# Cross-attention and a spectral product: the setup's products in native fp32, its scales from sums of magnitudes, the first keys placed by copies

## Chip, cores, metric

One NeuronCore of one Trainium2 chip runs the whole program. The metric is device time in microseconds; the kernel before takes 730.43 us (median of 3 runs, 730.19 to 730.58).

## The reference

x is [8, 1024, 512] float32, the context [8, 64, 512].

```python
n = layernorm(x)
q, k, v = n @ Wq.T + bq, ctx @ Wk.T + bk, ctx @ Wv.T + bv      # 16 heads of 32
x = x + softmax(q k.T / sqrt(32)) v @ Wo.T + bo
y = real(ifft(fft(layernorm(x)) @ w))                           # w complex, 512 x 512
x = x + y + bias
```

Both transforms and w are fixed for all rows, so the last product is layernorm(x) @ A, where A is a real 512 x 512 matrix that the kernel works out once, from w and a table of cosines and sines.

## The kernel before

The 8192 rows of x are 64 tiles of 128 rows, eight to a batch. Everything that a tile's products need is cut into a high and a low fp16 part, and a product is three fp16 products (high-high, high-low, low-high) that add up in PSUM. Parts are scaled by a power of two taken from the largest magnitude of the operand (the "gain"); the inverse goes into a factor that is applied when PSUM is read.

**The pipeline.** A tile goes through stages on five engines, and each engine works through *steps*. In step k TensorE does the scores of tile k-1, the queries of tile k+2, the values of k-3, the output projection of k-5 and the final product ("forward") of k-7, in this order (L1175). VectorE does, in step k, the statistics of tile k+7, the result of k-8, maximum and shift of the scores of k-1, then reading queries, attention output, the low parts, the residual of k-5 and its statistics (L952). ScalarE takes normalisations, exponentials and the high parts (L693), GpSimd (POOL) low parts, deviations, and the additions of bo and bias (L521), and SyncE (SP) issues all DMAs: loads of x, stores, and one transposing DMA for each of n1, q, the probabilities, o and n2 of a tile (L388). SyncE waits in its queue for what a DMA needs, so a transpose that isn't ready holds back all behind it. Every engine's order is written out by hand; steps -8 to 7 stand in the code one by one with the setup between them, batches 1 to 6 run in a loop, the last in plain code again.

**The setup** is woven into steps -8 to 7:
- the context is loaded by rows, turned on TensorE by four times four transposes (`turn`, L1032), and cut into two fp32r parts; so are Wk, Wv, the cosines and sines, the folded w and the spectra. fp32r is a rounded float32 that TensorE takes in one pass; each setup product is three of them (`key_products` L1037, `value_products` L1048, `spectrum` L1061, `matrix` L1076)
- VectorE finds peaks (`own_peak`, L769): a maximum of magnitudes over 128x2048 for Wq, keys, Wo, values and A. TensorE spreads each over the partitions (`share_peak`, L1090), and VectorE makes power, inverse and gain from it (`power`, `gain`)
- the keys are cut into two fp16 parts, and eight DMAs (`stack_keys`, L324) put them into `key_stack` in the layout that scores want; only after them `place_first_keys` (L676) copies batch 0 out, and the scores of tile 0 can start
- the values are cut for all batches at once and spread over `value_blocks` by four copies on ScalarE (`spread_high`) and four on VectorE (`spread_rest`)
- `spectrum(0..3)` stand as (0, 1) ahead of step 2 and (2, 3) ahead of step 3, `matrix(0..3)` as (0, 1) ahead of step 4 and (2, 3) ahead of step 5. Each pair of results is read by ScalarE (odd half) and VectorE (sum and difference) before the same banks are written again. A's peak is taken on VectorE; its gain comes after step 5, its low part (`matrix_rest`) after step 6. Forward of tile 0 (step 7) needs it.

Of the kernel before, what the change touches and what calls it, by code (L numbers as in the profile page):

```python
# [27 lines left out]
P = 128  # L28
# [5 lines left out]
TOP = 13  # L34
# [32 lines left out]
def xattn_ffn_kernel(nc, x, ctx, Wq, bq, Wk, bk, Wv, bv, Wo, bo, w_halves, w_middle, w_edge, bias, cos_sin, identity, out):  # L67
    B, S, D = x.shape
    KEYS = ctx.shape[1]
# [19 lines left out]
    with stack:  # L89
# [21 lines left out]
        peaks = sb("peaks", [P, 3, 8], F32)  # L111
        powers = sb("powers", [P, 8], F32)
        gains = sb("gains", [P, 3, 8], F32)
        factors = sb("factors", [P, 4], F32)
        minus_half = sb("minus_half", [P, 2], F32)
# [23 lines left out]
        sb("first_rows", [P, 4, TG, D], F32, early)  # L139
        ctx_raw = sb("ctx_raw", [P, C, D], F32, early)  # L140
        ahead = sb("ahead", [P, 2, 2, D], F32, early)
        turned = sb("turned", [P, 2, C, D], F32R, early)
        spectra = turned
        weight = sb("weight", [P, 2, C, D], F32R, early)
        weight_raw = sb("weight_raw", [P, C, D], F32, early)
        with nc.sbuf_tensor("plus", [P, 2, 2, D], F32) as plus:
            pass
        fold_low = sb("fold_low", [P, 2, 2, D], F32R, early)
        bv_rows = sb("bv_rows", [P, D], F32, early)
        sb("between", [P, D], F32, early)  # L150
        with nc.sbuf_tensor("mirror", [P, 2, 2, D], F32) as mirror:
            pass
        fold_high = sb("fold_high", [P, 2, 2, D], F32R, early)
        trig = sb("trig", [P, 2, 2, 2, HALF], F32R, early)
        sums = sb("sums", [P, 2, D], F32, early)
        odd = sb("odd", [P, 2, HALF], F32, early)
        early.close()
        folds = ahead[:].rearrange("p s y (n o) -> p s y n o", o=P)
        fold_parts = [whole[:].rearrange("p s y (n o) -> p s y n o", o=P) for whole in (fold_high, fold_low)]
# [24 lines left out]
        ctx_in, wk_in, wv_in, trig_in, ident_in = map(sem, ("ctx_in", "wk_in", "wv_in", "trig_in", "ident_in"))  # L184
        fold_in, middle_in, edge_in, wq_in, wo_in = map(sem, ("fold_in", "middle_in", "edge_in", "wq_in", "wo_in"))
        cols_in, bq_in, bv_in, rows_in = map(sem, ("cols_in", "bq_in", "bv_in", "rows_in"))

        turn_made, key_made, value_made, g_made, a_made = map(sem, ("turn_made", "key_made", "value_made", "g_made", "a_made"))
        turn_hi, turn_lo, key_kept, value_kept = map(sem, ("turn_hi", "turn_lo", "key_kept", "value_kept"))
        wk_hi, wk_lo, wv_hi, wv_lo = map(sem, ("wk_hi", "wk_lo", "wv_hi", "wv_lo"))  # L190
        wq_hi, wq_lo, wo_hi, wo_lo = map(sem, ("wq_hi", "wq_lo", "wo_hi", "wo_lo"))
        trig_hi, trig_lo, plus_made, minus_made, fold_made, cols_hi, cols_lo = map(
            sem, ("trig_hi", "trig_lo", "plus_made", "minus_made", "fold_made", "cols_hi", "cols_lo"))
        g_odd, g_sum, g_hi, g_lo, a_odd, a_sum = map(sem, ("g_odd", "g_sum", "g_hi", "g_lo", "a_odd", "a_sum"))
        peak_own, peak_all = ([sem(f"{name}_{col}") for col in range(7)] for name in ("peak_own", "peak_all"))
        chain, peak_taken = sem("chain"), sem("peak_taken")
        q_gain, k_gain, o_gain, v_gain, a_gain = map(sem, ("q_gain", "k_gain", "o_gain", "v_gain", "a_gain"))
        query_ready = sem("query_ready")
        kv_hi, kv_lo, keys_spread, values_spread = map(sem, ("kv_hi", "kv_lo", "keys_spread", "values_spread"))
# [67 lines left out]
        PQ, PB, PK, PV, PO, PA, PBIAS = range(7)  # L267
        SCORES, PROJ, FFN, QUERY = range(4)
        KEY_BANK = (4, 5, 6, 7)
        VALUE_BANK = (4, 5, 6, 7)  # L270
        SPECTRUM_BANK = (1, 2, 1, 2)
        MATRIX_BANK = (2, 3, 2, 3)
        SHARED = (PBIAS, PQ, PK, PO, PV, PA)

        def shared_peaks(col):

            return ps_spare[:, P * (col % 4):P * (col % 4) + P]
# [8 lines left out]
        def _(sp):  # L286
            for done in y_out:
                sp.sem_inc(done, 16)
            weight_rows = "(r p) f -> p r f"

            sp.dma_start(ctx_raw[:], ctx.rearrange("b k f -> (b k) f").rearrange(weight_rows, p=P)).then_inc(ctx_in, 16)
            sp.dma_start(ident[:], identity).then_inc(ident_in, 16)
            sp.dma_start(weight_raw[:], Wk.rearrange(weight_rows, p=P)).then_inc(wk_in, 16)
            sp.dma_start(wq_raw.rearrange("p (c n) -> p c n", c=C), Wq.rearrange(weight_rows, p=P)).then_inc(wq_in, 16)
            sp.dma_start(bq_rows[:], bq.partition_broadcast(P)).then_inc(bq_in, 16)
            sp.dma_start(bk_cols[:], bk).then_inc(cols_in, 16)

            def load_setup():

                sp.dma_start(sums[:].rearrange("p a n -> p (a n)"), cos_sin).then_inc(trig_in, 16)  # L300
# [3 lines left out]
                sp.dma_start(bv_rows[:], bv.partition_broadcast(P)).then_inc(bv_in, 16)  # L304
# [3 lines left out]
            def load_values():  # L308
                sp.wait_ge(wk_hi, 1)
                sp.wait_ge(wk_lo, 1)  # L310
                sp.dma_start(weight_raw[:], Wv.rearrange(weight_rows, p=P)).then_inc(wv_in, 16)

# [927 lines left out]
```

## Time and profile before

| | |
|---|---|
| median of 3 runs | 730.43 us |
| profiled execution: own time, span | 728.62 us, 726.8 us |
| mean granted TensorE clock | 0.974 |
| TensorE busy | 651.9 us (90%) |
| VectorE busy | 622.6 us (86%) |
| GpSimd busy | 592.8 us (82%) |
| ScalarE busy | 423.2 us (58%) |

The span is one execution from its first instruction to its last; around it lie 1.8 us. Positions are microseconds from the span's start. A matmul's duration includes its way through the array, so many in a row overlap and the spacing is less than a mean duration. The granted clock is 1.00 for TensorE's upper level, 2.4 GHz, and 0.50 for its lower, 1.2 GHz.

### The profile page before, as it was taken

Reading aid. Unit: us, or ns where it says so; the run is one execution under the profiler, and the core shown is the slowest. Engines: PE = TensorE matmul, PEld = TensorE weight load, DVE = VectorE, ACT = ScalarE, POOL = GpSimd, SP = SyncE. Lnnn points to the kernel's source line nnn. Section 1 sums busy time; section 2 is a strip of 40 time slices with the busy share of each in tenths; the row PEclk is TensorE's granted clock in tenths of the full one; section 3 lists DMA queues with packets and bytes.
Section 4 is the critical chain, followed back from the end, with each engine's and each line's share of the span. In section 5 each row is a group of like instructions: output and inputs, shape, how many; then the busy total and the mean of one; then the engine's idle time right before and its main releaser. Section 6 shows DMA issues by size and latency. Waiting matters only on the chain.

```text
span 726.8 us, 18240 instructions
## 1 busy us (share of the span) xinstructions
PE 651.9 (90%) x6108; PEld 337.9 (46%) x6108; DVE 622.6 (86%) x911; ACT 423.2 (58%) x562; POOL 592.8 (82%) x664
## 2 busy tenths in 40 slices
PE   3884887798999999999999999999999999999885
PEld 2552664344444444444444444444444444454432
DVE  4677889999889999989899998989898889899842
ACT  3535776665665666666666655666656666655510
POOL 3878885998787989899989998899989998974533
PEclk8897899999999999999999999999999999999988
DMA  8682677999999999999999999999999999999962
GB/s 324 228 209 67 111 155 150 176 212 213 204 225 218 226 214 213 213 222 221 221 208 222 218 212 220 214 222 217 221 213 214 214 219 185 204 195 191 192 107 87
DMA packets 418454, 145.26 MB, mean 200 GB/s; under 512 B 405106, under 2 KB 406770, under 8 KB 418164
## 3 DMA queue, kind: packets, MB, share of 16 engines
q1 hardware_dynamic: 418420, 144.83, 95.9%
q8 instruction: 19, 0.31, 0.2%
q14 instruction: 15, 0.12, 0.0%
HBM read 25.77 MB, written 16.78 MB: 59 GB/s over the span
## 4 chain that ended last, share of the span: by engine, by line
SPq 27%; DVE 20%; issue 15%; DMA 12%; PE 11%; POOL 9%; ACT 3%; DVEq 1%; POOLq 0%; ACTq 0%
DMA rows<-in_x_dram 8%; SPq L385 7%; SPq L371 4%; SPq L345 4%; SPq L378 4%; DVE most L893 4%; SPq L339 4%; PE ps_proj L1149 4%; PE ps_ffn L1160 4%; DVE o_parts L755 3%; POOL n_parts L422 3%; PE ps_q L1124 3%; DMA n2T<-n_parts 2%; DVE rows L878 2%; DVE rows L941 1%
## 5 line engine op out<-in xcount | busy, mean ns | idle before, releaser
L1160 PE MATMUL ps_ffn<-ffn,n2T 128*128 128x512 f16 x768 | 178.7, 383 | 25.6 <-DMA n2T<-n_parts 24.0
L1149 PE MATMUL ps_proj<-WoT,oT 128*128 128x512 f16 x768 | 178.8, 383 | 8.8 <-DMA oT<-o_parts 8.7
L1124 PE MATMUL ps_q<-WqT,n1T 128*128 128x512 f16 x768 | 180.0, 385 | 4.9 <-DVE WqT L791 2.9
L422 POOL TENSOR_TENSOR n_parts<-n,n_parts 128x512 f16<-128x512 f32 x128 | 155.7, 1233 | 32.7 <-ACT n_parts L552 32.7
L661 ACT ACTIVATE prob<-shifted,factors 128x1024 f32<-128x1024 f32 x64 | 73.6, 1150 | 177.9 <-DVE shifted L899 177.9
L1160 PEld LDWEIGHTS ps_ffn<-ffn,n2T 128*128 128x128 f16 x768 | 71.1, 98 | 130.9 <-DMA n2T<-n_parts 37.6
L501 POOL TENSOR_TENSOR rows<-rows,bias_rows 128x512 f32 (+1 forms) x64 | 114.9, 1795 | 0.0
L1149 PEld LDWEIGHTS ps_proj<-WoT,oT 128*128 128x128 f16 x768 | 71.1, 98 | 87.6 <-DMA oT<-o_parts 10.1
L1124 PEld LDWEIGHTS ps_q<-WqT,n1T 128*128 128x128 f16 x768 | 70.7, 99 | 86.8 <-issue 6.4
L929 DVE SCALAR_TENSOR_TENSOR prob_parts<-prob,prob_parts 128x1024 f16<-128x1024 f32 x64 | 93.6, 1462 | 5.5 <-ACT prob_parts L667 5.5
L422 POOL TENSOR_TENSOR q_parts<-q_sum,q_parts 128x512 f16<-128x512 f32 x64 | 87.5, 1366 | 0.0
L513 POOL TENSOR_TENSOR rows<-rows,bo_rows 128x512 f32 (+1 forms) x64 | 85.5, 1336 | 0.3
L552 ACT ACTIVATE n_parts<-n 128x512 f16<-128x512 f32 x128 | 79.7, 622 | 2.7
L899 DVE TENSOR_TENSOR shifted<-ps_s,most 128x1024 f32<-128x1024 f32 x64 | 78.4, 1225 | 2.7
L893 DVE TENSOR_REDUCE most<-ps_s 128x16 f32<-128x1024 f32 x64 | 77.7, 1214 | 0.0
L905 DVE BATCH_NORM_STATS2 stats<-rows 128x6 f32 (+1 forms) x64 | 44.2, 691 | 37.9 <-DMA rows<-in_x_dram 34.6
L635 ACT ACTIVATE n<-rows,minus_mean,rstd 128x512 f32 (+1 forms) x64 | 51.6, 806 | 43.0 <-POOL minus_mean L494 43.0
L667 ACT ACTIVATE prob_parts<-prob 128x1024 f16<-128x1024 f32 x64 | 67.6, 1057 | 3.1
L755 DVE TENSOR_TENSOR o_parts<-o_rows,o_parts 128x512 f16<-128x512 f32 x64 | 65.2, 1018 | 0.0
L643 ACT ACTIVATE n<-rows,minus_mean,rstd 128x512 f32 (+1 forms) x64 | 51.2, 800 | 20.9 <-POOL minus_mean L475 20.9
L1137 PEld LDWEIGHTS ps_o<-value_blocks,probT 128*128 128x128 f16 x1536 | 55.0, 97 | 14.8 <-DMA probT<-prob_parts 0.5
L878 DVE SCALAR_TENSOR_TENSOR rows<-ps_ffn,factors,rows 128x512 f32 (+1 forms) x64 | 47.1, 735 | 14.0 <-PE ps_ffn L1160 13.5
(121 smaller groups left out, 783.7 us busy)
## 6 DMA issues: line engine op xcount, KB each, us to landing
rows<-in_x_dram SPq DMA_DIRECT2D x32, 512.0 KB, 4.2
out_dram<-rows SPq DMA_DIRECT2D x32, 512.0 KB, 3.6
ctx_raw<-in_ctx_dram SPq DMA_DIRECT2D x1, 1024.0 KB, 5.2
weight_raw<-in_Wk_dram SPq DMA_DIRECT2D x1, 1024.0 KB, 7.4
ffn<-in_Wq_dram SPq DMA_DIRECT2D x1, 1024.0 KB, 9.6
ahead<-in_w_halves_dram SPq DMA_DIRECT2D x1, 1024.0 KB, 13.4
mirror<-in_w_halves_dram SPq DMA_DIRECT2D x1, 1024.0 KB, 15.4
weight_raw<-in_Wv_dram SPq DMA_DIRECT2D x1, 1024.0 KB, 11.0
```

Of the source, the lines that this page charges most:

```text
L422: return pool.tensor_tensor(to, whole, high, ALU.subtract)
L501: pool.tensor_tensor(row, row, bias_rows[:], ALU.add).then_inc(x2b_made, 1)
L513: pool.tensor_tensor(row, row, bo_rows[:], ALU.add).then_inc(xb_made, 1)
L552: return act.activation(to, whole, ACT.Copy)
L661: act.activation(prob[:], shifted[:].rearrange("p h n -> p (h n)"), ACT.Exp, scale=factors[:, SCORES:SCORES + 1]).then_inc(p_made, 1)
L755: return dve.tensor_tensor(to, whole, high, ALU.subtract)
L893: dve.tensor_reduce(most[:, t % 2], scores, AX.X, ALU.max).then_inc(s_max, 1)
L899: dve.tensor_tensor(shifted[:], scores, most[:, t % 2].unsqueeze(2).to_broadcast([P, HEADS, KEYS]), ALU.subtract).then_inc(s_shifted, 1)
L929: dve.scalar_tensor_tensor(out=prob_parts[:, t % 2, LOW], in0=prob[:], scalar=2.0 ** P_GAIN, in1=prob_parts[:, t % 2, HIGH], op0=ALU.mult, ...
L1124: last = pe.matmul(ps_q[:], n1T[:, t % 2, left, c], WqT[:, right, c], start=(c == 0 and i == 0), stop=(c == C - 1 and i == 2))
L1149: last = pe.matmul(ps_proj[:], oT[:, t % 2, left, c], WoT[:, right, c], start=(c == 0 and i == 0), stop=(c == C - 1 and i == 2))
L1160: last = pe.matmul(ps_ffn[:], n2T[:, t % 2, left, c], ffn[:, right, c], start=(c == 0 and i == 0), stop=(c == C - 1 and i == 2))
```

## The change

- The host hands the context over turned (512 x 512, features by rows). `turn`, the fp32r parts of context, Wk, Wv, table, folded w and spectra are gone: TensorE gets float32 operands. Keys are summed chunk by chunk of the inner dimension, as the 256 KB chunks of context and Wk land. The value product takes its bias as a fifth product with a row of ones.
- Wk, context, Wv and Wo have buffers of their own, so Wv and Wo no longer wait for an earlier weight to be read.
- The scale of keys, values, Wo and A now comes from the *sum* of magnitudes of each partition, which ScalarE's activation accumulates (`total`); VectorE's peaks over 128x2048 stay for Wq alone. Gains are one power of two larger (TOP 14).
- Keys come out of PSUM with the gain already applied. Batch 0's keys are copied into `batch_keys` by 4 small copies on ScalarE and 8 on VectorE; the eight DMAs into `key_stack` move behind steps 1 to 3.
- Values are cut and spread bank by bank: per bank one activation and four small ones on ScalarE, four small operations on VectorE that read PSUM.
- All four `spectrum` stand in one block after step 3, all four `matrix` in one after step 4, each still on two banks; `matrix_rest` stands ahead of step 6, not after it.
- `add_bo` on GpSimd handles tile k-2 in step k, where it handled k+2.
- The loads are reordered (below).

```diff
+            def load_keys(c):
+                sp.dma_start(ctx_raw[:, c], ctx.rearrange(by_part, p=P)[c]).then_inc(key_in[c], 16)
+                sp.dma_start(wk_raw[:, c], Wk.rearrange(by_part, p=P)[c]).then_inc(key_in[c], 16)
...
+            load_keys(0)
+            load(0, 0)
+            load_keys(1)
+            load_queries()
+            sp.dma_start(bq_rows[:], bq.partition_broadcast(P)).then_inc(bq_in, 16)
+            load_keys(2)
+            load_keys(3)
+            load(0, 2)
+            turn_n1(0, 0)
+            turn_n1(0, 1)
             load_values()
-            step(0, -4)
-            step(0, -3)
+            load(0, 4)
+            load_spectrum()
+            load(0, 6)
+            turn_n1(0, 2)
+            turn_q(0, 0)
             load_projection()
-            step(0, -2)
-            stack_keys()
-            step(0, -1)
+            turn_n1(0, 3)
+            step(0, 0)
             place_middle()
...
+            def total(to, whole, bias, junk):
+                if bias is None:
+                    return act.activation(junk, whole, ACT.Abs, accum_out=to)
+                return act.activation(junk, whole, ACT.Abs, bias=bias, accum_out=to)
...
+            def take_value(r):
+                act.wait_ge(v_gain, 1)
+                if r >= 2:
+                    act.wait_ge(v_lo, 4 * r - 4)
+                    act.wait_ge(v_spread, 4 * r - 4)
+                high(value_high[:, r % 2], banks[VALUE_BANK[r]], PV).then_inc(v_hi, 1)
...
             step(0, -1)
+            value_total(0)
+            step(0, 0)
+            value_total(1)
+            projection_weight_total()
+            keys_high()
+            value_total(2)
             projection_weight_high()
-            step(0, 0)
-            place_first_keys()
-            take_fold_high()
             step(0, 1)
-            values_high()
-            spread_high()
...
+            value_total(3)
+            take_value(0)
+            spread_value(0)
+            take_value(1)
             step(0, 2)
+            spread_value(1)
+            take_value(2)
+            spread_value(2)
+            take_value(3)
             step(0, 3)
+            spread_value(3)
+            for n in range(C):
+                spectrum_odd(n)
             step(0, 4)
+            for n in range(C):
+                matrix(n)
+            matrix_total()
             step(0, 5)
...
+            step(0, -1)
             step(0, 0)
+            keys_rest()
+            projection_factors()
+            projection_weight_rest()
             step(0, 1)
+            value_factors()
+            value_rest(0)
+            value_rest(1)
             step(0, 2)
+            value_rest(2)
+            value_rest(3)
             step(0, 3)
+            for n in range(C):
+                spectrum(n)
             step(0, 4)
+            for n in range(C):
+                matrix(n)
             step(0, 5)
+            matrix_factors()
+            matrix_rest()
             step(0, 6)
...
+            def key_products(c):
+                pe.wait_ge(key_in[c], 32)
+                for j in range(C):
+                    last = pe.matmul(banks[KEY_BANK[j]], wk_raw[:, c, P * j:P * j + P], ctx_raw[:, c], start=(c == 0), stop=(c == C - 1))
+                    if c == C - 1:
+                        last.then_inc(key_made, 1)
...
             key_products(0)
             key_products(1)
+            pe.wait_ge(ident_in, 16)
+            share("query", q_peak, 2)
             key_products(2)
             key_products(3)
+            share("key", k_peak, C)
             step(0, -2)
             value_products(0)
+            step(0, -1)
             value_products(1)
+            step(0, 0)
             value_products(2)
+            share("projection", o_peak, 1)
+            step(0, 1)
             value_products(3)
+            share("value", v_peak, C)
             step(0, 2)
             step(0, 3)
+            for n in range(C):
+                spectrum(n)
             step(0, 4)
+            for n in range(C):
+                matrix(n)
             step(0, 5)
+            share("matrix", a_peak, 1)
```

The three lists of calls are, in order, those of SyncE (with `load_keys` ahead), ScalarE (after `take_value`), VectorE (from the second `step(0, -1)`) and TensorE (after `key_products`).

## Rows read from the trace of the kernel before

**Rows 1.** By stage: length, busy PE PEld DVE ACT POOL, granted clock, DMA share, GB/s.
```profile
64.00:136.00 72.00, 54.42 (x551) 35.34 (x546) 64.12 (x97) 48.48 (x63) 55.84 (x53) 0.90 0.69 132
136.00:640.00 504.00, 485.54 (x4786) 240.17 (x4784) 460.77 (x671) 317.24 (x430) 452.65 (x518) 1.00 1.06 214
```

**Rows 2.** TensorE in order of time: start, duration, instructions; scores L1112, forward L1160.
```profile
133.90 2.75 PE L1160 MATMUL ps_ffn<-ffn,n2T 128*128 128x512 f16 x12 [2.58 <-DMA n2T<-n_parts]
136.58 0.64 PE L1112 MATMUL ps_s<-batch_keys,qT 64*128 64x64 f16 x32
...
640.72 0.64 PE L1112 MATMUL ps_s<-batch_keys,qT 64*128 64x64 f16 x32
```

**Rows 3.** VectorE in order of time: the statistics that open steps 1 to 7.
```profile
64.82 0.69 DVE L905 BATCH_NORM_STATS2 stats<-rows 128x6 f32<-128x512 f32 x1
...
82.73 0.68 DVE L905 BATCH_NORM_STATS2 stats<-rows 128x6 f32<-128x512 f32 x1
...
91.25 0.68 DVE L905 BATCH_NORM_STATS2 stats<-rows 128x6 f32<-128x512 f32 x1
...
99.78 0.68 DVE L905 BATCH_NORM_STATS2 stats<-rows 128x6 f32<-128x512 f32 x1
...
110.64 0.68 DVE L905 BATCH_NORM_STATS2 stats<-rows 128x6 f32<-128x512 f32 x1
...
119.35 0.69 DVE L905 BATCH_NORM_STATS2 stats<-rows 128x6 f32<-128x512 f32 x1
...
129.20 0.69 DVE L905 BATCH_NORM_STATS2 stats<-rows 128x6 f32<-128x512 f32 x1
```

**Rows 4.** VectorE's instruction groups in the first 120 us: mean ns of one.
```profile
L770 DVE TENSOR_REDUCE peaks<-wide 128x1 f32<-128x2048 f32 x3 | 6.8, 2282 | 0.2 <-ACT wide L598 0.2
```

**Rows 5.** TensorE in time: two float32 products of 128 columns, then 24 fp32r of 512.
```profile
23.48 0.60 PE L1096 MATMUL ps_spare<-ident,peaks 128*128 128x128 f32 x4
23.84 5.72 PE L1044 MATMUL ps_o<-turned,weight 128*128 128x512 f32 x24
```

**Rows 6.** One line's instructions, min/median/max ns: the first transposes, the shared peaks.
```profile
L1034 PE MATMUL ps_proj<-ident,ctx_raw x4: 421/421/421, 7.3 to 7.9; 128*128 128x128 f32 x4
...
L1096 PE MATMUL ps_spare<-ident,peaks x12: 271/275/421, 23.5 to 112.1; 128*128 128x128 f32 x12
```

**Rows 7.** A stretch of the spectra, busy time and granted clock (columns as in Rows 1).
```profile
72.00:78.00 6.00, 4.38 (x20) 4.41 (x21) 5.49 (x3) 5.86 (x6) 6.00 (x3) 0.50 0.26 37
```

**Rows 8.** DMA issues: line, count, KB each, median us from issue to landing.
```profile
ffn<-in_Wq_dram SPq DMA_DIRECT2D x1, 1024.0 KB, 9.6
...
n1T<-n_parts SPq DMA_TRANSPOSE x64, 3.6
```

**Rows 9.** All engines in order of time: a fold, a peak read, its first use.
```profile
21.45 4.61 POOL L435 TENSOR_TENSOR plus<-ahead,mirror 128x2048 f32<-128x2048 f32 x1
...
26.91 0.29 DVE L777 TENSOR_REDUCE peaks<-ps_spare 128x1 f32<-128x128 f32 x1
...
28.00 2.00 ACT L553 ACTIVATE WqT<-ffn,gains 128x2048 f16<-128x2048 f32 x1 [3.63 <-DVE gains L785]
```

**Rows 10.** ScalarE's groups in the first 120 us: mean ns of one.
```profile
L552 ACT ACTIVATE n_parts<-n 128x512 f16<-128x512 f32 x11 | 6.8, 622 | 0.2
...
L552 ACT ACT_TABLE_LOAD x1 | 1.3, 1283 | 0.7 <-PEq L1213 0.7
...
L630 ACT ACTIVATE odd<-ps_spare 128x256 f32<-128x256 f32 x2 | 0.8, 379 | 0.2 <-PE ps_spare L1085 0.2
```

**Rows 11.** VectorE's low parts of 128x2048, min/median/max ns.
```profile
L791 DVE SCALAR_TENSOR_TENSOR ffn<-wide,gains,ffn x3: 2320/2435/2779, 41.0 to 127.0; 128x2048 f16<-128x2048 f32 x3
...
L791 DVE SCALAR_TENSOR_TENSOR WoT<-weight_raw,gains,WoT x1: 3360/3360/3360, 60.3 to 60.3; 128x2048 f16<-128x2048 f32 x1
```

**Rows 12.** ScalarE in order of time: exponential and last high part of step 3.
```profile
94.34 1.15 ACT L661 ACTIVATE prob<-shifted,factors 128x1024 f32<-128x1024 f32 x1 [0.70 <-DVE shifted L899]
...
97.53 0.61 ACT L552 ACTIVATE q_parts<-q_sum 128x512 f16<-128x512 f32 x1
```

More of the change, by code:

```diff
@@ L568, in trig_high @@
-            def trig_high():
-                act.wait_ge(trig_in, 16)
-                high(trig[:, HIGH].rearrange("p y s n -> p (y s n)"), sums[:].rearrange("p a n -> p (a n)")).then_inc(trig_hi, 1)
-            def take_fold_high():
-                act.wait_ge(fold_made, 6)
-                high(fold_high[:].rearrange("p w y n -> p (w y n)"), ahead[:].rearrange("p w y n -> p (w y n)")).then_inc(cols_hi, 1)
+                return act.activation(to, whole, ACT.Identity, bias=0.0, scale=gains[:, col:col + 1])
@@ new lines, in take_key, with first_keys_high @@
+            def take_key(j):
+                act.wait_ge(k_gain, 2)
+                act.activation(wide[:, j], banks[KEY_BANK[j]], ACT.Identity, bias=bk_scaled[:, j:j + 1],
+                               scale=gains[:, PK:PK + 1]).then_inc(key_kept, 1)
+            def first_keys_high():
+                act.wait_ge(key_kept, C)
+                act.activation(key_first[:, HIGH], wide[:, :, 0:KEYS], ACT.Copy).then_inc(first_hi, 1)
+                act.wait_ge(filled, FILLS)
+                act.wait_ge(first_hi, 1)
+                for h in range(HPC):
+                    first = 2 * HD * (h % 2)
+                    act.activation(batch_keys[first:first + HD, 0, 0, h // 2::2], key_first[HD * h:HD * h + HD, HIGH],
+                                   ACT.Copy).then_inc(first_placed, 1)
@@ L976, in query_weight_rest, with matrix_factors @@
-            def query_weight_rest():
-                split_rest(0, WqT[:, LOW].rearrange("p c n -> p (c n)"), wq_raw, WqT[:, HIGH].rearrange("p c n -> p (c n)"), PQ,
-                           wq_hi, wq_lo)
-            for n in range(C):
-                turn(n)
+            def matrix_factors():
+                take_tops("matrix", slice(PA, PA + 1))
+                scale_of(one(PA), a_gain)
+                link(dve.tensor_scalar(factors[:, one(FFN)], powers[:, one(PA)], 2.0 ** -(TOP + LN_GAIN) / D, None, ALU.mult))
@@ L982, in _ @@
+            def matrix_rest():
+                dve.wait_ge(ffn_hi, 1)
+                dve.scalar_tensor_tensor(out=ffn[:, LOW], in0=wide[:], scalar=gains[:, one(PA)], in1=ffn[:, HIGH],
+                                         op0=ALU.mult, op1=ALU.subtract).then_inc(ffn_lo, 1)
+            step(0, -7)
+            step(0, -6)
             bias_peak()
-            key_weight_rest()
             query_weight_peak()
-            for k in range(-7, -3):
-                step(0, k)
             query_factors()
-            query_weight_rest()
```

668 lines of the change are left out of this document (294 added, 374 removed).

## The prediction

> **What bounds the kernel now.** I read the busy times by stage first. From 136 to 640 us TensorE is busy 485.5 of 504 us, VectorE 460.8 [rows 1], and tiles leave at a steady beat: the scores of tile 7 start at 136.58, those of tile 59, 52 steps on, at 640.72, 9.69 us each [rows 2]. No line of this stretch changes but one GpSimd addition. Ahead of it TensorE has work for 54.4 of 72 us, VectorE for 64.1 [rows 1], and every step opens on VectorE: steps 1 to 7 at 64.82, 82.73, 91.25, 99.78, 110.64, 119.35, 129.20 [rows 3], then forward of tile 0 from 133.90 to 136.65 [rows 2]. The chain of waits in that stretch goes through VectorE and ScalarE in turn, with TensorE waiting. So the time changes by as much as this opening gets shorter, nearly one for one: 590 us lie behind 136.58 whatever precedes it. What has to be worked out is where steps 1 to 7 come to lie.
>
> **Work removed.** VectorE loses the peaks over 128x2048 of keys, values, Wo and A, 4 x 2.28 = 9.1 us [rows 4], and the fp32r low parts. None of it counts where VectorE then waits, so the orders have to be walked through.
>
> **Native products.** Two float32 products of 128 columns appear as four instructions in 0.60 us, with 0.27 for one: three spacings in 0.33, 0.11 each [rows 5, 6]. A product is thus 0.22 us for 128 columns. Scaled by columns, one of 512 costs 0.86; if those 0.11 us are a floor of the instruction, not its columns, it costs two fp32r spacings of 5.72/24 = 0.24, 0.48 us [rows 5]. The bounds are 0.48 and 0.86; I take 0.86, the reading of the row of the same operand type. Three fp32r passes took 0.72. So keys go from 11.4 to 13.7 us, a value bank (five products) from 2.9 to 4.3, a spectrum or matrix of four 256-column products takes 1.7.
> The Trainium skill speaks against the change here: "FP8 and Floating Point Precision", section "TensorE Precision Notes", has true FP32 make four passes, against the three of the split; by it the sum is the one that I make, by the lower bound it is rival B's.
>
> **The opening to the keys.** Chunk 0 (0.5 MB) lands near 4.7 us and Wq, 2.5 MB in, near 10.6, by Wq's own landing before: issued at 2.5, 9.6 us later [rows 8], 3.06 MB in. The first products before take 421 ns, what the same instructions' slowest take, against 271 [rows 6]; I read that as the lower clock level. Eight products at 0.86, with 2 us more for a first 4 us at half rate, fill 4.7 to 13.6. Wq's peak ends there too (2.28, [rows 4], from 11.3), and keys end at 14.2 + 2 x 3.44 = 21.1. ScalarE's sums trail by 0.75, four shares take 0.9, reading 512 columns 0.7, power to gain 0.8, the scaled bias 0.2: gain at 24.6. A gain in use 1.1 us after the peak is read is what rows 9 show.
>
> **TensorE sets the next stretch.** Queries 0, values 0, queries 1, values 1, queries 2: 22.9 + 3 x 2.75 + 2 x 4.3 = 39.7. Beside it runs GpSimd: folding (4.6 us, [rows 9]) stands ahead of the low part of n1 of tile 3, which ends at 35.5; its transpose is queued behind 2 MB (Wo, table, two bias tiles) and lands near 41. ScalarE waits for that with its high part of tile 5, and behind it in its queue lie tile 2's q part and the sum of value bank 1 (to 43.0), Wo's sum (2.0, to 45.0) and the keys' high part (2.0, to 47.0). Then VectorE: keys' low part 2.7, Wo's gain 1.0; ScalarE Wo's high part 2.0; VectorE Wo's low part 2.9. The two low parts lie between 2.3 and 3.4 [rows 11], since GpSimd is folding. Step 1 opens at 55.6, 9.2 us ahead of 64.82.
>
> **Steps 1 to 7.** ScalarE is through its part of a step 98.1 - 91.25 = 6.9 us after VectorE opens it [rows 3, 12], 6.4 without the o part (steps 1, 2). A quarter's high part is 0.6, four small spreads 1.2 (of 256 elements, at 0.38 each less overlap, [rows 10]); VectorE's four, 1.4.
> - 1 to 2: 6.4, sum of bank 3 0.8, share 0.9, gain 1.5, then two banks' high parts and one spread 2.4, low part 1.5: 13.5. Opens at 69.1.
> - 2 to 3: 6.4, spread 1.2, high 0.6, spread 1.2, high 0.6, low part 1.5: 11.5. At 80.6, 10.7 ahead of 91.25.
> - 3 to 4: the block of spectra. ScalarE 6.9, last spread 1.2, odd half 0.3, VectorE's sum 0.7; only then are the two banks free and spectra 2 and 3 can be made. TensorE has stood idle some 9 us; in the same situation the granted clock was 0.50 [rows 7], so they take 5.2, not 3.4. Then 0.4 and 0.7: 15.4. At 96.0.
> - 4 to 5: the same with the matrix, 6.9 + 1.0 + 3.4 + 1.1 = 12.4. At 108.4.
> - 5 to 6: TensorE, free at 107.4, needs 6.8 for scores, queries, values and projection of tile 0; residual, probability low part and statistics end at 116.8; gain 1.1, A's high part 2.0 with VectorE waiting, low part 2.3 [rows 11]: 13.9. At 122.3, 2.9 *behind* 119.35. Before, the high part ran beside step 6.
> - 6 to 7: 9.85 before [rows 3], less the low part that now stands ahead: 7.6. At 129.9, against 129.20.
> So a lead of 9.2 us grows to 13.6 at step 2 and is spent by three queues: 10.7, 3.8, 2.2, -2.9, -0.7.
> Forward of tile 0: GpSimd takes step 6's deviations at 128.1 for 2.6 us, n2's low part ends at 131.8, the transpose lands 3.3 later; 135.2 to 137.9, 1.3 behind 136.65. Mean of both engines +1.0.
>
> **Edits that I take at little.** The accumulating activation is nowhere in the trace: between nothing and one small ScalarE operation, 0.38 [rows 10], each. Some six lie on the path (0 to 2.3 us); 0.8 is taken, nearer the low end since the sum leaves with the activation. The first keys' copies (done near 31) hide behind value products to 44; without that cover they cost their 3. SyncE's key DMAs behind the probability transposes hold back loads by 1.6 us a pair, with x two steps ahead; cover gone, 1.6. Moving GpSimd's addition from k+2 to k-2 keeps it in its slot of the step; the residual needs it three steps later; nothing, or 1.3 in the tail. TOP changes numbers only. Wv and Wo without waits: nothing now waits for them.
> The sum: +1.0 + 0.8 = +1.8 us. The profiled execution takes 728.62 with a span of 726.8, 1.8 below the median of 730.43; the difference is applied to the median: 732.2 us.
>
> **Rivals.**
> B, the lead survives: a native product of 512 columns takes 0.48 us. For it: the lower bound above; against: it would make float32 no dearer than two rounded passes. Keys end 3.1 us sooner, the next stretch then waits for GpSimd and gains no more, spectra save 2.0, matrices 1.6: 1.8 - 6.7 = -4.9, 725.5 us. It decides below about 0.66 us a product; landings and clock half as friendly give a smaller gain of the same kind.
> C, the switch: ScalarE's magnitude function evicts the exponential's table. One load is 1.28 us [rows 10], and only one occurs before. From step 1 on two sums (bank 3, A) each cost a load and a return, 5.1 us: 737.3. The same size would come of four accumulations at the upper bound with clock drops at two more blocks.
> The Trainium skill, "ScalarE: Activation LUTs", section "Table sets: the hidden batching unit", puts the magnitude in every set, the exponential's too, which would make this nothing; no row here shows the function.
> D, absorbed: the steady stretch has 18.5 us of TensorE idle in 504 [rows 1], a step's start one way or the other is taken up in its first batch: 730.4 us. Against: those gaps recur at every batch.
>
> **How the numbers follow.** Within 0.2%, 1.46 us, a measurement of this kernel tells nothing from no change. Forecast 0.43 (own range 730 to 735; 0.13 of it within 0.2%), B 0.33, C 0.14, D 0.10. Faster 0.33, same 0.13 + 0.10 = 0.23, slower 0.30 + 0.14 = 0.44. The range, 725.5 to 736.5, reaches to B's time and nearly to C's; the forecast's terms add landing (1.5), low parts (1 each), accumulation (1.5) and clock (1.8) to either side.
>
> **What would show it.** Step 1 opens near 55.6 on VectorE, step 3 near 80.6, then the lead falls by 7 in the spectrum block and by 5 around step 6. Native products at 0.86 spacing. TensorE at 0.50 for spectra 2 and 3. A's high part with VectorE idle 2.0 ahead of step 6. I am wrong if VectorE opens step 7 before 127, if a second table load appears, or if the beat between steps 8 and 60 differs by over 0.03 us.

## The result: 740.6 us against 730.3, ten slower where two were forecast

The changed kernel takes 740.55 us (median of 4 runs, 739.02 to 742.32), the kernel before beside it 730.31 (728.91 to 730.58): a ratio of 1.0146, 95% interval 1.0118 to 1.0175. The forecast was 732.2, its range to 736.5. The direction was right; the added time was between five and six times what I gave it. The number nearest to it, rival C's 737.3, came from a mechanism that did not occur. The profiled execution took 742.32 with a span of 740.5, clock 0.969. It is the slowest of the four, so the traces stand 13.7 us apart, the medians 10.2. Two of the eight executions of the kernel before that stood beside the last experiment, copies_as_maximum, took 2312 us and are left out of its ratio.

By stage, the columns as in [rows 1]:

```profile
64.00:150.00 86.00, 56.22 (x498) 34.70 (x499) 61.27 (x106) 50.32 (x78) 32.68 (x38) 0.82 0.59 118
150.00:654.00 504.00, 488.02 (x4792) 240.93 (x4791) 458.34 (x671) 316.21 (x428) 454.75 (x518) 1.00 1.07 215
```

The steady stretch is what it was: TensorE 488.0 of 504 us against 485.5. The opening needs 86 us for what took 72, and the engines hardly work longer in it: TensorE 56.2 us after 54.4, ScalarE 50.3 after 48.5, VectorE 61.3 after 64.1, GpSimd 32.7 after 55.8. The added time is waiting. Where it lies is seen in the openings of steps 1 to 7 on VectorE, which answer to [rows 3] (start, duration, line):

```profile
61.00 0.68 DVE L915 BATCH_NORM_STATS2 stats<-rows 128x6 f32<-128x512 f32 x1
...
77.05 0.69 DVE L915 BATCH_NORM_STATS2 stats<-rows 128x6 f32<-128x512 f32 x1
...
90.60 0.70 DVE L915 BATCH_NORM_STATS2 stats<-rows 128x6 f32<-128x512 f32 x1
...
107.07 0.68 DVE L915 BATCH_NORM_STATS2 stats<-rows 128x6 f32<-128x512 f32 x1
...
119.93 0.69 DVE L915 BATCH_NORM_STATS2 stats<-rows 128x6 f32<-128x512 f32 x1
...
134.63 0.68 DVE L915 BATCH_NORM_STATS2 stats<-rows 128x6 f32<-128x512 f32 x1
...
142.22 0.66 DVE L915 BATCH_NORM_STATS2 stats<-rows 128x6 f32<-128x512 f32 x1
```

| step opened | 1 | 2 | 3 | 4 | 5 | 6 | 7 |
|---|---|---|---|---|---|---|---|
| before | 64.82 | 82.73 | 91.25 | 99.78 | 110.64 | 119.35 | 129.20 |
| forecast | 55.6 | 69.1 | 80.6 | 96.0 | 108.4 | 122.3 | 129.9 |
| after | 61.00 | 77.05 | 90.60 | 107.07 | 119.93 | 134.63 | 142.22 |
| error so far | +5.4 | +8.0 | +10.0 | +11.1 | +11.5 | +12.3 | +12.3 |

Against the kernel before, a lead of 3.8 us at step 1 grows to 5.7 at step 2 and is 0.6 at step 3; then 7.9 are lost in the block of spectra, 2.0 in that of matrices and 6.0 ahead of step 6, of which step 7 gives 2.3 back. TensorE in time shows the stalls (in brackets the idle time before, and its releaser) and the two ends of the steady stretch, which answer to [rows 2]:

```profile
43.25 4.09 PE L1115 MATMUL ps_q<-WqT,n1T 128*128 128x512 f16 x12 [3.75 <-DVE q_sum L897]
...
68.06 2.08 PE L1086 MATMUL ps_spare<-ident,peaks 128*128 128x128 f32 x8 [8.06 <-ACT odd L557]
...
100.51 3.71 PE L1060 MATMUL ps_spare<-trig,ahead 128*128 128x256 f32 x8 [10.37 <-DVE spectra L881]
...
148.38 4.43 PE L1156 MATMUL ps_ffn<-ffn,n2T 128*128 128x512 f16 x12 [2.15 <-DMA n2T<-n_parts]
152.74 0.64 PE L1103 MATMUL ps_s<-batch_keys,qT 64*128 64x64 f16 x32
...
654.46 0.64 PE L1103 MATMUL ps_s<-batch_keys,qT 64*128 64x64 f16 x32
```

After each idle stretch the same instructions last about twice as long: the four shares (products that spread a sum over the partitions) 2.08 us (1.16 in another place of the same trace), a spectrum 3.71 (1.89 for the next). That is TensorE at the lower of its two clock levels (the granted clock is 0.50 from 68 to 70 us); the granted clock of the whole opening is 0.82 against 0.90. Queries 2 (4.09 us instead of 2.76, granted clock 0.50 from 43 to 45) and forward of tile 0 (4.43 instead of 2.75, granted clock 0.50 from 148.4 to 151) are two more such places. From tile 7 to tile 59 it takes 501.7 us, 9.65 a step against 9.69, so 2.4 us of the 16.2 by which tile 7 is late are given back.

Now the cause of the first stall. The eight small key copies on VectorE (count, shortest/median/longest in ns, first and last start), and GpSimd beside them:

```profile
L835 DVE COPY batch_keys<-key_first x4: 1076/1742/4451, 30.8 to 37.6; 32x256 f16<-32x256 f16 x4
L840 DVE COPY batch_keys<-key_first x4: 215/220/1072, 39.9 to 41.5; 32x256 f16<-32x256 f16 x4
```

```profile
30.75 1.15 POOL L441 TENSOR_TENSOR q_parts<-q_sum,q_parts 128x512 f16<-128x512 f32 x1
31.87 4.51 POOL L449 TENSOR_TENSOR plus<-ahead,mirror 128x2048 f32<-128x2048 f32 x1
36.34 1.16 POOL L441 TENSOR_TENSOR n_parts<-n,n_parts 128x512 f16<-128x512 f32 x1
37.45 2.35 POOL L455 TENSOR_TENSOR mirror<-mirror,ahead 128x1024 f32<-128x1024 f32 x1
39.75 1.16 POOL L441 TENSOR_TENSOR n_parts<-n,n_parts 128x512 f16<-128x512 f32 x1
```

A copy costs 0.22 us where nothing disturbs it. Here five of eight last as long as the GpSimd instruction beside them: 1.08 beside 1.15, 4.45 beside 4.51, two that sum to about 3.5 beside 1.16 and 2.35, 1.07 beside 1.16. Together 10.9 us, where I had written 3 and hidden them. GpSimd loses nothing: its fold took 4.52 us in e1_fold_later, where VectorE was idle beside it.

### The profile page after: what moved, and what is told of

Same layout as the page of the kernel before. It is cut to its first block, busy times and chain, and to the rows that moved or that the text cites. A ratio compares the mean times of both kernels' runs of the same rounds, so it can differ in the third digit from the quotient of the medians.

```text
span 740.5 us, 18149 instructions
## 1 busy us (share of the span) xinstructions
PE 664.1 (90%) x6048; PEld 330.3 (45%) x6048; DVE 613.6 (83%) x914; ACT 426.2 (58%) x592; POOL 575.6 (78%) x660
## 4 chain that ended last, share of the span: by engine, by line
PE 20%; DVE 19%; SPq 19%; issue 13%; DMA 12%; POOL 10%; ACT 5%; DVEq 1%; POOLq 1%; ACTq 0%
SPq L389 5%; PE ps_ffn L1156 5%; PE ps_proj L1145 5%; PE ps_q L1115 5%; DMA rows<-in_x_dram 5%; DMA n2T<-n_parts 4%; POOL n_parts L441 4%; DVE o_parts L769 4%; SPq L345 3%; DVE most L903 3%; SPq L373 3%; SPq L382 3%; SPq L339 3%; DMA oT<-o_parts 2%; DVE rows L951 2%
## 5 line engine op out<-in xcount | busy, mean ns | idle before, releaser
L441 POOL TENSOR_TENSOR n_parts<-n,n_parts 128x512 f16<-128x512 f32 x128 | 153.6, 1217 | 46.4 <-ACT n_parts L551 46.4
L507 POOL TENSOR_TENSOR rows<-rows,bias_rows 128x512 f32 (+1 forms) x64 | 116.4, 1819 | 0.0
L939 DVE SCALAR_TENSOR_TENSOR prob_parts<-prob,prob_parts 128x1024 f16<-128x1024 f32 x64 | 90.8, 1419 | 4.5 <-ACT prob_parts L683 4.5
L441 POOL TENSOR_TENSOR q_parts<-q_sum,q_parts 128x512 f16<-128x512 f32 x64 | 90.0, 1406 | 2.9 <-ACT q_parts L551 2.9
L519 POOL TENSOR_TENSOR rows<-rows,bo_rows 128x512 f32 (+1 forms) x64 | 81.4, 1272 | 0.5
L915 DVE BATCH_NORM_STATS2 stats<-rows 128x6 f32 (+1 forms) x64 | 44.2, 690 | 41.1 <-DMA rows<-in_x_dram 37.8
L493 POOL TENSOR_SCALAR vareps<-moments 128x2 f32<-128x2 f32 x32 | 18.0, 564 | 53.8 <-DVE moments L919 52.2
```

What stands on the lines that cost most here:

```text
L441: return pool.tensor_tensor(to, whole, high, ALU.subtract)
L507: pool.tensor_tensor(row, row, bias_rows[:], ALU.add).then_inc(x2b_made, 1)
L519: pool.tensor_tensor(row, row, bo_rows[:], ALU.add).then_inc(xb_made, 1)
L939: dve.scalar_tensor_tensor(out=prob_parts[:, t % 2, LOW], in0=prob[:], scalar=2.0 ** P_GAIN, in1=prob_parts[:, t % 2, HIGH], op0=ALU.mult, ...
```

## The experiments

All are compared by their medians with the kernel before on the same chip, and by the openings of the steps in their traces. The openings are the finer measure: the median of the changed kernel stood at 740.55 us once and at 743.24 another time. This is the whole table (us, VectorE; the last column is the ratio to the kernel before with its interval):

| kernel | 1 | 2 | 3 | 4 | 5 | 6 | 7 | median | ratio |
|---|---|---|---|---|---|---|---|---|---|
| e1_fold_later | 59.07 | 75.11 | 88.67 | 106.45 | 119.30 | 134.00 | 141.60 | 739.65 | 1.0144 (1.0115 to 1.0174) |
| e2_copies_on_scalar | 58.77 | 74.80 | 88.35 | 105.28 | 118.13 | 132.83 | 140.43 | 740.84 | 1.0166 (1.0135 to 1.0197) |
| e3_rest_after_6 | 62.38 | 78.44 | 92.01 | 109.11 | 121.96 | 131.99 | 141.84 | 740.85 | 1.0160 (1.0123 to 1.0197) |
| e4_three_banks | 60.58 | 76.64 | 90.22 | 105.00 | 116.13 | 130.85 | 138.44 | 738.46 | 1.0132 (1.0095 to 1.0169) |
| control_after | 61.74 | 77.79 | 91.35 | 108.09 | 120.94 | 135.65 | 143.24 | 743.24 | 1.0210 (1.0165 to 1.0256) |
| opening_in_order | 55.36 | 71.41 | 84.97 | 101.34 | 114.20 | 128.90 | 136.49 | 736.48 | 1.0138 (1.0101 to 1.0174) |
| values_in_order | 64.66 | 75.35 | 87.02 | 104.61 | 117.47 | 132.16 | 139.76 | 738.29 | 1.0166 (1.0125 to 1.0208) |
| all_in_order | 58.31 | 70.05 | 81.73 | 96.54 | 108.25 | 118.27 | 128.12 | 725.79 | 0.9974 (0.9945 to 1.0003) |
| all_again | 57.80 | 69.53 | 81.20 | 96.02 | 107.92 | 117.95 | 127.79 | 724.98 | 0.9975 (0.9956 to 0.9995) |
| folding_early_gain_inside | 53.06 | 64.30 | 75.98 | 88.92 | 100.04 | 110.06 | 119.91 | 718.59 | 0.9894 (0.9862 to 0.9927) |
| fewer_value_products | 55.74 | 66.44 | 78.12 | 92.93 | 104.45 | 114.47 | 124.31 | 724.04 | 0.9949 (0.9925 to 0.9973) |
| copies_as_maximum | 61.95 | 78.01 | 91.58 | 108.25 | 121.11 | 135.82 | 143.42 | 744.18 | 1.0244 (1.0202 to 1.0286) |

The distance from step 7's opening to the end of the span is 597.6 in the kernel before, 598.3 in the changed one, and 594.9 to 599.8 in these twelve. What the opening gains or loses arrives at the end: rival D, that the steady stretch takes it up, is refuted over a range of 23 us.

How well the openings repeat is seen where an edit touches nothing. In the kernels that leave these instructions as the changed kernel has them, the intervals from 1 to 2, 2 to 3, 4 to 5 and 5 to 6 agree within 0.03 us. Two places repeat less well. Five kernels that are the same up to step 1, but for the form of the eight copies (the changed kernel, e3, e4, control_after, copies_as_maximum), open it between 60.58 and 62.38. And eight kernels with the same block of spectra take 16.4 to 17.8 us from 3 to 4, since TensorE's clock rises at different points of it: spectrum 3 took 1.9 us in the changed kernel, 3.17 in e1_fold_later and 2.98 in values_in_order, the last two at a granted clock of 0.50 for their first 2 us.

### One stall at a time

**e1_fold_later** takes the folding away from beside the copies:

```
-  fold_rows_plus()          # GpSimd
   n1_rest(0, 3)
-  fold_rows_minus(0)
   step(0, 0)
+  fold_rows_plus()
+  fold_rows_minus(0)
```

> Edit: on GpSimd the fold (one 4.5 us and two 2.35 us additions) moves behind step 0, away from VectorE's first-key copies; VectorE's order is untouched. My theory: the eight copies take 0.22 us each and are held by GpSimd's instructions (after: the first four take 9.1 us in all, 1.1 to 4.5 each). Then they end near 33 instead of 41.7, step 1 opens on VectorE near 56 instead of 61.0, and all later steps move by 5: 735.5 us. Rival, copies from one quarter of the partitions to another are slow in themselves: the four still take about 9 us, step 1 stays at 61.0, 740.5 us. Rival, ScalarE's queue sets step 1 anyway: copies short, but step 1 within 1 us of 61.0, 740 us.

**e2_copies_on_scalar** leaves the folding and moves VectorE's eight copies behind ScalarE's four.

> Edit: the eight copies go to ScalarE (12 copies there at 0.43 us), GpSimd's order is untouched. My theory: ScalarE stands idle from 35 to 43 us, so 3.5 us more there cost nothing, and VectorE is free for the queries of tile 1: step 1 opens near 56 to 57, 735.5 to 736.5 us. Rival, the fold also delays the low parts of GpSimd and with them everything: step 1 above 60, 740 us.

Both made VectorE free in time: queries 2 start at 39.3 us in the first and 39.9 in the second, instead of 43.25. That the copies are held by GpSimd is shown, and the rival of copies slow in themselves falls. But both expectations for step 1 were missed: 59.07 where 56 was expected, 58.77 where 56 to 57 was. Against the five openings of 60.58 to 62.38 above that is a gain of about 2 us (1.5 to 3.6), which the medians don't show. Of e1_fold_later, the copies:

```profile
L835 DVE COPY batch_keys<-key_first x4: 215/222/1207, 30.7 to 32.4; 32x256 f16<-32x256 f16 x4
L840 DVE COPY batch_keys<-key_first x4: 215/216/220, 32.7 to 33.4; 32x256 f16<-32x256 f16 x4
```

and ScalarE and VectorE further on in time:

```profile
44.16 0.63 ACT L551 ACTIVATE n_parts<-n 128x512 f16<-128x512 f32 x1 [6.51 <-DMA n1T<-n_parts]
...
49.60 4.07 DVE L769 TENSOR_TENSOR ffn<-wide,ffn 128x2048 f16<-128x2048 f32 x1 [6.63 <-ACT ffn L551]
```

The same low part in the changed kernel, where no fold stands beside it:

```profile
53.09 2.36 DVE L769 TENSOR_TENSOR ffn<-wide,ffn 128x2048 f16<-128x2048 f32 x1 [4.88 <-ACT ffn L551]
```

The copies cost 0.22 each, but for one beside a GpSimd instruction. Then ScalarE waits 6.5 us, to 44.2, for the transpose of tile 3, which is queued behind 2 MB of loads; in e2_copies_on_scalar it waits to 44.3. In the changed kernel the copies hid that wait, for they ended at 41.7 themselves. Two stalls of nearly equal end lay beside each other, and taking one away uncovers the other. That is one reason why so little was gained. The other is the edit itself: in e1_fold_later the keys' low part can start 3.5 us earlier than in the changed kernel (49.60 against 53.09), but the moved fold now stands beside it, so that it takes 4.07 instead of 2.36 and 1.7 of the 3.5 are lost again. In e2_copies_on_scalar it starts 3.3 earlier and takes 3.35, beside another GpSimd instruction.

**e3_rest_after_6** puts A's low part back behind step 6, where it was.

> Edit: A's low part on VectorE stands after step 6, as in the kernel before, no longer ahead of it. My theory: VectorE's 2.1 us wait for A's high part goes, step 6 opens near 130 instead of 134.6, step 7 near 139.8 instead of 142.2, forward of tile 0 starts 3 to 4 us sooner: 736.5 to 738 us. Rival, forward waits for A's low part, which now ends later: it ends near 139.8, well ahead of the transposed tile, so this would show as forward at 148 as now and 740.5 us.

Its trace begins 1.4 us late at step 1. From 5 to 6 it takes 10.0 instead of 14.7, from 6 to 7 9.8 instead of 7.6: 2.4 us gained together. Forward of tile 0 starts at 146.51 instead of 148.38, so the rival, that forward waits for A's low part, falls. The time doesn't show the gain: 740.85 where 736.5 to 738 was expected.

**e4_three_banks** gives the spectra and the matrices three banks in turn, so that of four only one waits for a bank:

```
-SPECTRUM_BANK = (3, 1, 3, 1)
-MATRIX_BANK = (2, 3, 2, 3)
+SPECTRUM_BANK = (3, 1, 2, 3)
+MATRIX_BANK = (2, 3, 1, 2)
```

TensorE's waits for free banks change with them.

> Edit: spectra on banks 3, 1, 2, 3 and matrices on 2, 3, 1, 2: three are made without a wait for a reader, only the fourth waits. My theory: the two-bank ring costs the block of spectra 2 to 3 us and the block of matrices 1.8: step 4 opens near 104.5 instead of 107.1, step 5 near 115.5 instead of 119.9, 736 to 737 us. Rival, ScalarE's and VectorE's reading in turn sets the block: step 5 above 118.5 and 739.5 us or more.

From 3 to 4 it takes 14.8 instead of 16.5, from 4 to 5 11.1 instead of 12.9: 3.4 us, close to what was expected at the openings; the time, 738.46, stays above the 736 to 737 expected. None of these four times alone could tell 2 us from nothing, and the changed kernel did not run beside them. It does beside the next three kernels, on one chip.

### Covers taken away together

**control_after** is the changed kernel again.

> The changed kernel again, as the measure for the three kernels beside it on the same chip. The first runs each removed one stall and moved the time little; both theories say that this one takes 738 to 741 us, with step 1 opening at 61.0 on VectorE and step 7 at 142.2.

It took 743.24, some 3 us above its first median, its trace 1 us late at step 7.

**opening_in_order** has the folding a step later and two more edits:

```
   load_projection()         # SyncE: now Wo alone
   turn_n1(0, 3)
   step(0, 0)
+  load_rows()               # the table and both rows of biases
...
-  keys_rest()               # VectorE
   projection_factors()
+  keys_rest()
   projection_weight_rest()
```

> The folding a step later (copies cheap), the table and the two rows of biases loaded behind the transposes of step 0, and VectorE taking Wo's gain ahead of the keys' low part. Theory of stacked covers: with the copies alone cheap, ScalarE waited to 44.2 for a transpose behind 2 MB of loads; without those it waits for queries 2 until 42.9, and Wo's high part no longer waits for the keys' low part: step 1 opens at 54.4 to 56 instead of 61.0, step 7 5 to 6 earlier, time 5 to 6 below the changed kernel. Rival, later steps absorb it: step 1 opens early but step 7 within 1 us of 142.2 and the time within 1 us.

Step 1 opens at 55.36, 6.4 earlier than in the control, step 7 6.8 earlier, and the time is 6.8 less. So the stalls that cover each other, with Wo's order, are worth some 6 us together, and about 2 if only the copies are made cheap. No run has the loads alone or Wo's order alone. By the traces, the transpose releases ScalarE at 41.20 instead of e1's 44.16, and ScalarE starts Wo's sum 1.9 earlier than there; the rest of the 3.7 between the two openings of step 1 comes with Wo's order. The rival (absorbed later) falls.

**values_in_order** has ScalarE's last sum and the value gain ahead of step 1, and the high parts ahead of the spreads:

```
   projection_weight_high()  # ScalarE
-  step(0, 1)
   value_total(3)
   take_value(0)
-  spread_value(0)
   take_value(1)
+  step(0, 1)
+  spread_value(0)
   step(0, 2)
-  spread_value(1)
   take_value(2)
-  spread_value(2)
+  spread_value(1)
   take_value(3)
+  spread_value(2)
```

and `value_factors()` ahead of `step(0, 1)` on VectorE.

> Bank 3's sum, the value gain and the first two high parts stand ahead of step 1 instead of behind it, and in the next block both high parts come ahead of the second spread. Theory (the added serial exchanges between the steps are the loss): step 1 opens 1.4 to 3 later, the interval from step 1 to 2 falls from 16.0 to about 11.5, that from 2 to 3 from 13.5 to about 11.6; step 7 some 4 to 5 earlier, time 4 to 5 below the changed kernel. Rival, the steady part's own pace sets the end: time within 1 us of it.

Step 1 opens 2.9 later, then the intervals are 10.7 and 11.7 instead of 16.0 and 13.6. At step 7 3.5 are left, a little under what was expected, since the interval from 3 to 4 took 17.6 (spectrum 3 at the lower clock, see above); the time is 5.0 less.

**all_in_order** is both, with e3's and e4's edits.

> Both of these, the third bank for spectra and matrices, and the low part of A behind step 6. Theory: gains at different places of one serial chain add up: 5.5 (opening), 5 to 8 (values, more since the share is then made at full clock), 3.3 (banks), 1.7 (A), so step 7 opens at 126 to 129 and the time is 15 us or more below the changed kernel, 724 to 727, under the kernel before. Rival: the gains overlap or are absorbed, 732 or more.

Step 7 opens at 128.12, 15.1 earlier than in the control, and the time falls by 17.4 to 725.79: the gains add up (6.8, 3.5, 3.4 and 2.4 at step 7 make 16.1), and the kernel before is reached. **all_again** settles by how much:

> The same kernel as all_in_order, once more in more rounds, since its interval touched 1. Both theories: 724 to 728 us, a ratio of 0.995 to 0.999 to the kernel before.

Its interval, 0.9956 to 0.9995, lies below 1.

### What the products cost, and what the two engines' order costs

**fewer_value_products** is all_in_order with `for c in range(1)` in the value products; three quarters of the values' sums are left out.

> all_in_order with one of the four chunks of context and Wv in the value products: it leaves out three quarters of the values' sums. 12 float32 products of 512 columns go, 10.3 us of TensorE between 27 and 54. Theory (the exchanges between ScalarE and VectorE set the opening, not the products): step 1 opens 1 to 3 us earlier than 58.3 and the time falls by no more than 3.5. Rival, the native product's price decides the opening: step 1 opens 5 to 8 earlier, time 5 to 8 less.

With 10.3 us less of products, step 1 opens 2.1 us earlier than in all_again on the same chip, step 7 3.5 earlier (the interval from 1 to 2 shrank by 1.0 as well, by what I did not settle), and the time is 0.9 less, with intervals of the ratios that overlap. The rival, that the price of the value products decides the opening by 5 to 8 us, falls. Two limits of this run: TensorE, now idle for 4.85 us ahead of Wo's share, is granted 0.50 from 42 to 46 us and takes 3.85 us for queries instead of 2.76, which hides a part of what the products would give back; and the products of keys, spectra and matrices stay as they were.

The price itself was as forecast. In the trace of the changed kernel two products of 512 columns (four instructions) start 1.72 us after two others, 0.86 each:

```profile
16.96 1.88 PE L1031 MATMUL ps_s<-ctx_raw,wk_raw 128*128 128x512 f32 x4
18.68 1.88 PE L1031 MATMUL ps_o<-ctx_raw,wk_raw 128*128 128x512 f32 x4
20.40 1.88 PE L1031 MATMUL ps_s<-ctx_raw,wk_raw 128*128 128x512 f32 x4
```

In all_in_order the low parts of keys and of Wo stand beside the folds. VectorE and GpSimd in order of time:

```profile
44.56 4.53 POOL L452 TENSOR_TENSOR plus<-ahead,mirror 128x2048 f32<-128x2048 f32 x1
...
47.98 3.26 DVE L772 TENSOR_TENSOR ffn<-wide,ffn 128x2048 f16<-128x2048 f32 x1
49.17 4.28 POOL L458 TENSOR_TENSOR mirror<-mirror,ahead 128x1024 f32<-128x1024 f32 x1
51.17 4.43 DVE L856 SCALAR_TENSOR_TENSOR WoT<-wo_raw,gains,WoT 128x2048 f16<-128x2048 f32 x1
53.41 4.38 POOL L458 TENSOR_TENSOR mirror<-ahead,mirror 128x1024 f32<-128x1024 f32 x1
```

Alone the keys' low part takes 2.28 (below), a low part of this size [rows 11] at least 2.32, a difference on GpSimd 2.35. Read as turns, every end comes out: VectorE waits for the fold's end at 49.09, then works 2.2 to 51.24; GpSimd works from there to 53.45, VectorE to 55.60, GpSimd to 57.79. That is how two engines look that take turns by whole instructions, and not two that slow each other: an instruction's time in the profile holds the wait for its turn.

**folding_early_gain_inside** uses that:

```
   n1_rest(0, 3)             # GpSimd
-  step(0, 0)
+  n1_rest(0, 4)
+  q_rest(0, 1)
   fold_rows_plus()
   fold_rows_minus(0)
   fold_rows_minus(1)
+  deviation1(0, 7)
...
-  value_factors()           # VectorE: into step 1,
-  step(0, 1)                # ahead of its p_rest(0, 0)
...
+  step(0, 1)                # ScalarE: ahead of take_value(0)
   take_value(0)
   take_value(1)
-  step(0, 1)
...
-  spread_value(3)           # ScalarE: behind three odd halves
```

> On top of all_in_order: the three long folds stand in GpSimd's idle stretch before tile 7's deviations (38 to 47 us) and not beside VectorE's low parts; VectorE takes the value gain inside step 1 while ScalarE makes the exponentials; ScalarE's last spread stands behind the odd halves. Theory of the serial chain: the keys' and Wo's low parts take 2.3 to 2.5 us each (3.26 and 4.43 beside the folds), step 1 opens near 53 instead of 58.3, step 2 near 65 instead of 70.1, the interval from 3 to 4 is 13 instead of 14.8; step 7 opens at 121 to 123, time 718 to 721 us, 1.0 to 1.4% under the kernel before. Rival: TensorE's value products, to 54.7, set the opening, and step 7 comes within 2 us of 128.1.

```profile
47.55 2.28 DVE L775 TENSOR_TENSOR ffn<-wide,ffn 128x2048 f16<-128x2048 f32 x1
49.86 3.28 DVE L859 SCALAR_TENSOR_TENSOR WoT<-wo_raw,gains,WoT 128x2048 f16<-128x2048 f32 x1
53.06 0.68 DVE L921 BATCH_NORM_STATS2 stats<-rows 128x6 f32<-128x512 f32 x1
```

The keys' low part now takes its 2.28; Wo's still meets a low part of GpSimd (3.28). Steps 1 and 2 open at 53.06 and 64.30, step 7 at 119.91, a microsecond better than expected, and the time is 718.59 us: 1.06% under the kernel before (0.73 to 1.38%) and some 25 under the control. TensorE's value products did not hold step 1 up; inside it ScalarE waits 4.5 us for them, to 54.3.

**copies_as_maximum** asks whether it is the copy, as an operation, that has to wait. The changed kernel, with

```
-dve.tensor_copy(to, part)
+dve.tensor_tensor(to, part, part, ALU.max)
```

> The changed kernel with VectorE's eight key copies written as the maximum of a tile with itself, which gives the same values: same shape, same place beside GpSimd's folding. In the changed kernel five of the eight copies end with a GpSimd instruction each (1.08, 4.45, 1.1, 2.35, 1.07 us against 0.22 alone). Theory (a copy is let through only between two GpSimd instructions, an operation of two inputs shares with them): the eight take 2 to 5 us in all instead of 10.9, the folding takes longer than 4.51, queries 2 start at 39.4, not 43.3; the step openings move by at most 2 us, as with the folding moved, and the time by no more. Rival (whatever VectorE does waits there): 10 us or more for the eight, step 1 at 61 to 62.

```profile
L835 DVE TENSOR_TENSOR batch_keys<-key_first x4: 1125/1796/4499, 30.9 to 37.9; 32x256 f16<-32x256 f16 x4
L840 DVE TENSOR_TENSOR batch_keys<-key_first x4: 280/284/1121, 40.3 to 42.0; 32x256 f16<-32x256 f16 x4
```

My theory fell: the eight take 11.4 us, the five that meet a GpSimd instruction wait for it as the copies did, and step 1 opens at 61.95. I had expected sharing because I had read 3.26 and 4.43 above as two slowed operations; read as turns they say the same as the copies.

## Why the prediction was wrong, by its own steps

- **"The first keys' copies hide behind value products to 44; without that cover they cost their 3."** This step failed. They took 10.9 us, ended at 41.7, and TensorE waited for VectorE behind them (queries 2 begin at 43.25; I had them end at 39.7). The step valued eight copies at their size and looked for cover on TensorE, but not at what GpSimd does in 31 to 42 us, though the prediction itself had it folding there [rows 9] and let that folding lengthen the low parts. The Trainium skill, "SBUF — State Buffer", section "Who interferes with whom", has the rule: VectorE and GpSimd share a pair of ports as an exclusive lock, held for the whole instruction; copies that enter a two-port mode and operations with two inputs from SBUF take part in it. The traces agree on both kinds, with 4.45 us beside a fold of 4.51 for the copy, and 4.50 beside one of 4.56 for the maximum of two inputs.
- **The opening to step 1, 55.6.** 5.4 us early. All of it lies ahead of the keys' low part: the keys' high part ended at 53.06, not 47.0, while the two low parts took 2.36 and 2.59, not 2.7 and 2.9. Of these 6.1 us e1_fold_later, where the copies are cheap, takes away 3.5 (its high part ends at 49.57). These 3.5 are the stall of the copies, together with the lower clock at which queries 2 ran behind it (4.09 instead of 2.76). The other 2.6 stand in e1's trace: the transpose of tile 3 released ScalarE at 44.2, not 41. The queue behind 2 MB, ScalarE waiting for it, and Wo's order behind it were as written; the landing was mis-sized by 3. TensorE's own stretch was put 2.4 too short as well: with cheap copies queries 2 still end at 42.1, not 39.7.
- **Intervals 1 to 2 and 2 to 3**, 13.5 and 11.5, came out 16.05 and 13.55. The order was as written; the terms were small. The four shares were made at the lower clock, 2.08 against 0.9 (and 1.16 at the upper). Four spreads take 1.73, not 1.2: 0.43 each and one after the other, where I had 0.38 "less overlap" [rows 10]; four low parts of 64x256 take 2.03, not 1.4 or 1.5; a high part 0.69, not 0.6. I had applied the idle TensorE to the spectra and not to the shares, which stand behind 8 us of idling just the same.
- **The block of spectra**, 15.4, came out 16.47, with TensorE at its lower level for spectrum 2 (3.71) as written, but not for spectrum 3 (1.9), and also waiting 10.4 where I said 9. Both together are near the 5.2 that I gave them; the rest is the spread and the reading ahead of them. The matrices' 12.4 came out 12.86, step 5 to 6 13.9 came out 14.70 (the operations on A took 1.9, 2.0 and 2.7 us), and 6 to 7 7.6 came out 7.59. The shape that the forecast gave, a lead spent in three queues, is what happened; it was spent from a lead of 5.7, not 13.6. Forward of tile 0 was to end at 137.9, 8.0 after step 7 opens; it ended 10.6 after, with 1.7 of the difference from the lower clock. The steps show that no single term makes the error of 12.3 us at step 7: 5.4 are the opening, 4.6 the exchanges over the values, 1.5 the two blocks, 0.8 what stands ahead of step 6.
- **Native products at 0.86** held (rival B, at 0.48, is refuted). What B's price would have given to keys, spectra and matrices no run shows; fewer_value_products speaks of value products alone, where three quarters of them gone moved step 1 by 2.1 us and the time by 0.9. **Rival C** is refuted: the trace has one table load, 1.28 us. By the rule that the prediction cited from the Trainium skill, "ScalarE: Activation LUTs", section "Table sets: the hidden batching unit", this is as it should be, and the trace agrees. **Accumulations** show as reads of 0.19 us each, the low end.
- **Rival D** falls by the column of step 7, above. My bound on the beat was missed, though: 9.65 against 9.69 a step is 0.047, more than 0.03.
- **The chances.** I gave 0.33 to faster on the strength of rival B, one price of one operation. No rival held copies that wait for GpSimd, or a sum of small mis-sizings with one sign; the last is what all intervals but 6 to 7 turned out to be. The last sentence of C came nearest: its clock drops occurred (queries 2, the shares, forward of tile 0), its dear accumulations did not.

What remains open: the height of the changed kernel from chip to chip (740.55, 743.24 on two, with its step 7 at 142.2 and 143.2), what the loads and Wo's order are worth singly, and why its steady stretch gives back 2.4 us.

## What to carry to other kernels

When work is moved onto VectorE, list what GpSimd does in the same microseconds, and price each operation that shares the ports at the length of the GpSimd instruction that it may meet; small operations suffer most in proportion. If removing the stall that a trace names gains little, look at which wait ends next, and at what the moved work now stands beside, before dropping the theory: here the first of three stalls was worth about 2 us alone and all three some 6 together. And in a chain of two engines handing work to each other, put what neither needs yet (spreads, the next gain) into the gaps of the chain. Here order, loads and banks together were worth more than three quarters of the value products: the same products took 743 us in one order and 719 in another.

## What the runs showed of the hardware

- VectorE and GpSimd alternated by whole instructions: a 0.22 us copy of 32x256 f16 took 4.45 beside a 4.51 us addition. In folding_early_gain_inside the query sum, which reads one of its inputs from PSUM, kept its 0.75 beside GpSimd's first difference (both from 41.7), which kept its 2.35, and statistics of one input their 0.68 beside its low part of queries (from 53.06).
- The loser was either engine: GpSimd's 128x1024 difference took 4.28 and 4.38 instead of 2.35 where VectorE's low part had begun first, and in the changed kernel its low part of queries took 3.20 instead of 1.15 beside the keys' low part, begun 0.17 earlier.
- After 8 us of idling TensorE's four shares of 128x128 took 2.08 us instead of 1.16, and after 5.9 to 10.4 us a spectrum took 3.6 to 3.8 instead of 1.89, at the lower clock level. In fewer_value_products work taken from TensorE left it idle for 4.85 us, at a granted clock of 0.50, and the queries behind took 3.85 instead of 2.76. Where all_in_order let the value shares follow the products within 0.8 us, they took 1.16.
